# Expert outputs of two thirds of the tokens scattered straight to token order by GpSimd, in place of tile stores and 22 gathers

## The chip, the cores and the metric

The kernel runs on one core of one Trainium2 chip. The metric is the device time of one execution in microseconds (us). The times of before are three runs; beside them stands one profiled execution, from which every row below is taken.

## The reference, cut to what matters

Input `x` has 4 sequences of 1024 tokens of 128 features. The first half is a linear attention with a gated delta rule; of its scan only the last third of the outputs is used, spread so that they land on every third token:

```python
out3 = jnp.stack([z, z, o], axis=2).reshape(B, 3 * N, H, HD)
out = out3[:, -N:]
```

So 1368 tokens ("mixed") get an attention output and the other 2728 ("others") get none: their rows are known long before the scan ends. The second half is a feed-forward layer with one shared network and 16 routed experts, top 1:

```python
logits = x @ w_router.T
_, top_idx = jax.lax.top_k(logits, TOP_K)          # TOP_K = 1
mask = jax.nn.one_hot(top_idx, E, dtype=logits.dtype).sum(axis=1)
scores = jax.nn.sigmoid(logits) * mask
...
out = shared + expert_out.sum(axis=0)
```

Everything is float32.

## The kernel before, in words

The program is written engine by engine with semaphores; each engine runs its list in order, and the order of that list is the order of the work. All arrays sit in SBUF as 128 partitions; a row tile is 128 tokens. `OTHERS` has 22 row tiles and `MIXED` has 11.

**Routing.** Each token gets a slot so that tokens of one expert lie in common tiles of 128 slots: 38 tiles (19 pairs) for others, 26 tiles (13 pairs) for mixed. The scaled rows are scattered to DRAM by slot (`scatter_tile`, one indirect DMA for each row tile, issued by GpSimd), loaded back a pair of tiles at a time by SyncE, and run through the expert of each tile. For one pair `k` TensorE does `x_transposes(k)` (L2213), `gate_up` (L2219), `h_transposes` (L2226) and `down` (L2236); ScalarE does `copy_x`, `silu` (L1048), `copy_h` (L1052) and, for others, `copy_y` (L1057) into `e_y`, which has two buffers; VectorE does `gate` (L1566). TensorE's order inside pair `k` is: `gate_up(k+1)` first half, `h_transposes(k)`, `gate_up(k+1)` second half, `x_transposes(k+2)`, `down(k)`.

**Where the pairs of others run.** `RUNS[0]` is pairs 0 to 11, beside the chain; `RUNS[1]` is pairs 12 to 18, one for each scan step; `RUNS[2]` is the 13 pairs of mixed, at the end.

**The chain.** Between two scans the kernel combines 63 chunk matrices in series on VectorE: for chunk `m` a product (L1777, into `ch_pr`), then a reduction (L1782). Before each reduction GpSimd must have copied one column of chunk sums into `ch_pr` (L1342, counted by `s_cb`); with two buffers it can be at most two chunks ahead of VectorE. VectorE's gate of pair `k` stands behind chunk `36 + 3k`. On GpSimd's list the 22 scatters of others are interleaved with chunks 2 to 28, and three stores (L1321, `starts_out`) and three loads (L1331, `starts_in`) of chunk states stand behind chunks 53, 57 and 62 and at the end.

**The second scan.** Eleven steps `i`. In each, VectorE does for half `h`: `products` (L1669, reads `state` and `steps`, both SBUF), then `update`: L1683, L1686 (needs GpSimd's `decayed`), L1690 (writes `state`). GpSimd's list for a step is `decayed` of half 0 and 1 (L1159), then `qs` of half 0 and 1 (L1365, each behind the new state of its half). TensorE sums over heads (L2276, L2277, L2279) and puts the work of one pair between.

**Outputs of others before the change.** SyncE stores each pair's `e_y` by slot into DRAM `ys_others` (L585, L722). When the second scan is over GpSimd gathers these rows back by slot, 14 row tiles at once and 8 more behind the 11 scatters of mixed (L1185), and VectorE adds them to `xf` in `others_out` (L1870). The mixed pairs write straight to `out` by token: GpSimd converts the token numbers that travel with each row (`tokens`, L1376) and issues two indirect DMAs for each pair (L1394).

**SyncE's loads.** In `RUNS[0]` the load of pair `k` (L578) waits until `x_transposes(k-2)` has freed its buffer; in `RUNS[1]` there is one buffer, and the load (L718) waits for the transposes of the pair before.

Of the kernel before, what the change touches and what calls it, by code (L numbers as in the profile page):

```python
# [6 lines left out]
F32 = mybir.dt.float32  # L7
# [9 lines left out]
HD = D // H  # L17
# [55 lines left out]
def constants():  # L73
# [20 lines left out]
    parts["token_mixed"] = tokens_of(MIXED)  # L94
    parts["prefer"] = np.tile(E - np.arange(E)[None, :], (P, 1))
# [126 lines left out]
def build(nc, a, out, xs, ys, scr):  # L222

    ctx = ExitStack()
    with ctx:
# [8 lines left out]
        slots = nc.dram_tensor("slot_rows", ((MIXED.tiles + 1) * P, 2 * D + 1), F32).ap()  # L234
        out_rows = out.rearrange("b n d -> (b n) d")
# [4 lines left out]
        zeros = sb("zeros", [P, HALF])  # L240
# [6 lines left out]
        warm = sb("warm", [P, 4])  # L247

# [19 lines left out]
        ch_pr = early[:, at:at + 2 * 4 * HD * (HD + 1)].rearrange("p (b v i j) -> p b v i j", b=2, v=4, i=HD)  # L268
# [90 lines left out]
        for t in (MIXED, OTHERS):  # L359
            q = {}  # L360
            fb[t.name] = q
            if t is OTHERS:
# [8 lines left out]
                q["scaled"] = [r[:, k * D:(k + 1) * D] for r in held for k in range(2 * HALF // D)][0:t.n]  # L371
# [57 lines left out]
        assert 2 * U * (P + D) <= left.shape[1]  # L429
        e_in = left[:, 0:2 * U * D].rearrange("p (b u d) -> p b u d", b=2, u=U)  # L430
        e_xT = left[:, 2 * U * D:2 * U * (P + D)].rearrange("p (b u d) -> p b u d", b=2, u=U)
# [3 lines left out]
        e_to = sb("e_to", [P, MIXED.tiles // U, U], I32)  # L435
# [26 lines left out]
        def b_out_of(b):  # L462
# [19 lines left out]
        s_eh, s_eht, s_ehc, s_ey, s_eo, s_ew = (sem("s_e_h"), sem("s_e_h_transposed"), sem("s_e_hT"), sem("s_e_y"),  # L482
                                                sem("s_e_out"), two("s_e_written"))
        s_gat, s_fin, s_out = two("s_gathered"), sem("s_final"), sem("s_out")
# [4 lines left out]
        AHEAD = 14  # L489
        VAR_HALF = OGROUPS[1][1]  # L490
        TB = {OTHERS.name: 0, MIXED.name: OTHERS.n}
# [7 lines left out]
                Run(MIXED, 0, MIXED.tiles // U, both, ((BESIDE + 1) // 2 + both - BESIDE, BESIDE // 2))]  # L499
# [66 lines left out]
        def routed(t):  # L566
            return (xs[t.name].rearrange("(m p) d -> p m d", p=P), ys[t.name].rearrange("(m p) d -> p m d", p=P))

        def pairs_in_out(engine, run):
            x_in, y_out = routed(run.t)  # L570

            def load(i, k):

                if type(i) is not int or i + k >= 2:
                    engine.wait_ge(s_et, i + (k + run.g0 - 1))
                elif run.g0:
                    engine.wait_ge(s_et, run.g0)
                engine.dma_start(e_in[:, k % 2], x_in[:, bass.ds(i * U + (k + run.first) * U, U), :]  # L578
                             ).then_inc(s_ei[k % 2], 16)

            def pair(i, k, ahead):
                if ahead > 2:
                    load(i, k + 3)
                engine.wait_ge(s_eo, i + (k + run.g0 + 2))
                engine.dma_start(y_out[:, bass.ds(i * U + (k + run.first) * U, U), :], e_y[:, k % 2]  # L585
                             ).then_inc(s_ew[k % 2], 16)

            for k in range(3):
                load(0, k)
            over_pairs(run, pair)  # L590

        @block.sync
        def _(sp):
# [27 lines left out]
            sp.wait_ge(s_zero, 3)  # L621
# [31 lines left out]
            for b in range(B):  # L653
# [11 lines left out]
            sp.wait_ge(s_zero, 2)  # L665
            t = OTHERS
            sp.dma_start(xs[t.name].rearrange("(m p) d -> p m d", p=P),
                         zeros[:, 0:D].unsqueeze(1).to_broadcast([P, t.tiles + 1, D])).then_inc(s_xz, 16)
            sp.dma_start(ys[t.name][t.tiles * P:, :], zeros[:, 0:D]).then_inc(s_xz, 16)
            sp.wait_ge(s_zero, 5)  # L670
# [42 lines left out]
            run = RUNS[1]  # L713
            x_in, y_out = routed(run.t)

            def load_one(i):
                sp.wait_ge(s_et, i + run.g0)
                sp.dma_start(e_in[:, 0], x_in[:, bass.ds((i + run.first) * U, U), :]).then_inc(s_ei[0], 16)  # L718

            def store_one(i):  # L720
                sp.wait_ge(s_eo, i + (run.g0 + 2))
                sp.dma_start(y_out[:, bass.ds((i + run.first) * U, U), :], e_y[:, 0]).then_inc(s_ew[0], 16)  # L722

            load_one(0)
            load_one(1)
            for i in range(2, run.n):
                load_one(i)
                store_one(i - 2)
            store_one(run.n - 2)
            store_one(run.n - 1)  # L730
# [4 lines left out]
            def load_rows(k):  # L735
                b = k % DEEP
                if k >= DEEP:
                    sp.wait_ge(s_eo, k - DEEP + run.g0 + 2)
                    sp.wait_ge(s_to, k - DEEP + 1)
                sp.dma_start(e_row[:, b], x_in[:, k * U:(k + 1) * U, :]).then_inc(s_row[b], 16)  # L740
# [18 lines left out]
            for k in range(2, run.n):  # L759
                if k + 2 >= DEEP and k + 2 < run.n:  # L760
                    load_rows(k + 2)
                if k == 3:
                    sp.wait_ge(s_fin, 3)
# [4 lines left out]
            for k in (0, 1):  # L768
                sp.wait_ge(s_sent[k], 16 * U * ((run.n + 1 - k) // 2))
# [1634 lines left out]
```

## Time and profile before

| what | value |
|---|---|
| time before, median of 3 runs | 597.74 us (596.1 to 599.1) |
| the profiled execution's own time | 596.39 us |
| its span, first to last instruction | 594.6 us |
| what lies around the span | 1.79 us |
| granted TensorE clock, mean | 0.975 |
| busy: PE, DVE, ACT, POOL | 86%, 79%, 47%, 66% |

The stages, by the span's own clock: first scan until about 295 us; the chain, first beside the shared network of others (295 to 340), then beside expert pairs 0 to 11 (340 to 392); the second scan with pairs 12 to 18 (392 to about 461) and without pairs until 490; the rest of the attention output, normalisation, routing and shared network of mixed (490 to 527); the mixed pairs (527 to the end). Names: PE is TensorE, PEld its weight loads, DVE VectorE, ACT ScalarE, POOL GpSimd, SP SyncE. L-numbers are lines of the kernel before. "Idle before" in a row is idle time of that engine just before the instruction, with what ended it.

### The profile page before, as it was taken

How to read it: one execution, taken by the hardware profiler on the slowest of the kernel's cores; microseconds unless marked ns; L12 is line 12 of the kernel's file. 1: busy time of each engine (PE TensorE's matmuls, PEld its weight loads, DVE VectorE, ACT ScalarE, POOL GpSimd, SP SyncE). 2: the span in 40 equal slices, each digit the busy share in tenths (PEclk: the TensorE clock that was granted, in tenths of full speed). 3: DMA queues.
4: the chain of work that ended last, by engine and by line, in shares of the span. 5: the costliest groups of instructions: out<-in, count | busy, mean ns of one | idle time of the engine just before them, and what ended most of it. 6: DMA issues, size and time to landing. Idle time of an engine off the chain costs nothing.

```text
span 594.6 us, 7034 instructions
## 1 busy us (share of the span) xinstructions
PE 508.5 (86%) x1845; PEld 268.5 (45%) x1845; DVE 468.4 (79%) x784; ACT 277.4 (47%) x579; POOL 390.6 (66%) x402
## 2 busy tenths in 40 slices
PE   3788989999999988888878698989999998739893
PEld 2533434455455533334345455644554344425562
DVE  4699899899898989999978888669999988513331
ACT  3558554454455544422355246554644425604341
POOL 3367897869686877875778532437767767574553
PEclk9999999999999999998999989999999998979997
DMA  6910115940000079100071112410000001143440
GB/s 169 216 37 22 31 45 141 300 105 0 1 1 1 12 187 358 45 1 1 15 186 50 44 53 75 110 49 28 26 28 18 10 1 50 58 150 81 117 116 0
DMA packets 42410, 43.63 MB, mean 73 GB/s; under 512 B 4776, under 2 KB 35622, under 8 KB 41992
## 3 DMA queue, kind: packets, MB, share of 16 engines
q1 hardware_dynamic: 38212, 36.66, 23.0%
q0 software_dynamic: 3120, 6.09, 3.6%
q10 hardware_dynamic: 1040, 0.43, 0.3%
q8 instruction: 16, 0.26, 0.2%
q14 instruction: 22, 0.18, 0.1%
HBM read 24.79 MB, written 19.37 MB: 74 GB/s over the span
## 4 chain that ended last, share of the span: by engine, by line
PE 55%; DVE 17%; issue 8%; POOL 7%; ACT 7%; SPq 3%; DMA 2%; POOLq 0%; DVEq 0%; ACTq 0%
PE ps L2219 10%; DVE grown L1676 6%; PE ps L2236 5%; PE ps L2168 4%; PE ps L2169 4%; PE ps L2178 4%; POOL grown L1280 4%; PE ps L2276 3%; PE ps L2279 3%; PE ps L2277 3%; DVE ps L1710 3%; PE ps L1933 3%; PE ps L2155 2%; PE ps L2226 2%; PE ps L2143 2%
## 5 line engine op out<-in xcount | busy, mean ns | idle before, releaser
L1280 POOL TENSOR_TENSOR grown<-grown 128x512 f32<-128x512 f32 x64 | 80.6, 1268 | 55.6 <-DVE grown L1698 55.1
L1676 DVE TENSOR_TENSOR grown<-ps,steps 128x1536 f32<-128x1536 f32 x64 | 112.2, 1753 | 2.0 <-DVE ps L1710 0.5
L2168 PE MATMUL ps<-grown,cst 128*128 128x512 f32 x128 | 69.6, 626 | 17.8 <-DVE grown L1676 16.1
L2219 PE MATMUL ps<-steps 128*128 x128 | 69.2, 639 | 5.8 <-issue 5.0
L1031 ACT ACTIVATE uv<-ps 128x512 f32<-128x512 f32 x64 | 38.1, 597 | 72.6 <-DVE grown L1698 72.3
L1159 POOL TENSOR_TENSOR uv<-uv,steps 128x512 f32<-128x512 f32 x64 | 67.5, 1077 | 2.2 <-ACT uv L1031 2.2
L2169 PE MATMUL ps<-grown,cst 128*128 128x512 f32 x128 | 66.2, 599 | 0.0
L2178 PE MATMUL ps<-uv,cst 128*128 128x512 f32 x128 | 60.4, 594 | 0.5 <-POOL uv L1159 0.5
L1365 POOL TENSOR_TENSOR early<-state,qT 128x512 f32<-128x512 f32 x22 | 37.6, 1711 | 32.2 <-DVE state L1690 32.2
L1566 DVE TENSOR_TENSOR e_h<-rk,ps 128x256 f32<-128x256 f32 x64 | 25.4, 418 | 40.1 <-PE ps L2226 20.3
L1698 DVE TENSOR_TENSOR grown<-ps,steps 128x512 f32<-128x512 f32 x64 | 43.5, 680 | 6.3 <-PE ps L2168 5.9
L1710 DVE TENSOR_TENSOR ps<-ps,grown 128x512 f32<-128x512 f32 x60 | 41.6, 694 | 8.6 <-POOL grown L1280 7.6
L1704 DVE TENSOR_TENSOR ps<-ps,steps 128x512 f32<-128x512 f32 x64 | 44.2, 691 | 1.7 <-PE ps L2169 1.7
L2168 PEld LDWEIGHTS ps<-grown,cst 128*128 128x128 f32 x128 | 21.5, 191 | 50.5 <-DVE grown L1676 38.6
L1048 ACT ACTIVATE rk<-ps 128x256 f32<-128x256 f32 x64 | 23.9, 384 | 42.8 <-PE ps L2219 42.6
L1394 POOL DMA_INDIRECT out<-e_y,e_to x26 | 25.8, 991 | 24.3 <-DVE e_y L1887 20.1
L2236 PE MATMUL ps<-steps,e_hT 128*128 x256 | 36.0, 283 | 3.3 <-ACT e_hT L1052 3.3
L2169 PEld LDWEIGHTS ps<-grown,cst 128*128 128x128 f32 x128 | 24.6, 192 | 31.2 <-issue 31.2
L2178 PEld LDWEIGHTS ps<-uv,cst 128*128 128x128 f32 x128 | 24.2, 190 | 31.2 <-issue 29.7
L1342 POOL COPY early<-early 128x32 f32<-128x32 f32 x63 | 20.4, 331 | 26.5 <-DVE early L1782 26.1
L2236 PEld LDWEIGHTS ps<-steps,e_hT 128*128 128x128 f32 x256 | 31.5, 191 | 10.0 <-issue 9.0
L1097 ACT ACTIVATE uv<-steps,cst 128x128 f32<-128x128 f32 x88 | 30.6, 510 | 8.4 <-PE ps L2279 8.4
(255 smaller groups left out, 1035.9 us busy)
## 6 DMA issues: line engine op xcount, KB each, us to landing
steps<-gate_up_proj SPq DMA_DIRECT2D x1, 4096.0 KB, 15.6
slot_rows<-no_row SPq DMA_DIRECT2D x1, 3469.5 KB, 16.4
steps<-slot_rows SPq DMA_DIRECT2D x13, 257.0 KB, 3.2
xs_others<-zeros SPq DMA_DIRECT2D x1, 2496.0 KB, 10.8
steps<-xs_others SPq DMA_DIRECT2D x19, 128.0 KB, 2.2
ys_others<-e_y SPq DMA_DIRECT2D x19, 128.0 KB, 1.8
early<-chain_m SPq DMA_DIRECT2D x4, 512.0 KB, 6.1
xf<-x SPq DMA_DIRECT2D x4, 495.0 KB
```

Of the source, the lines that this page charges most:

```text
L1031: S.activation(ucopy[:, h], bank[2 * h + 1], ACT.Copy).then_inc(s_uc[h], 1)
L1159: return G.tensor_tensor(wide(dst, w), wide(src, w), per_col(tile, k, 1, h, w), ALU.mult)
L1280: G.tensor_tensor(decayed[:, h], decayed[:, h], work[:, h, 1], ALU.add).then_inc(s_add[h], 1)
L1676: V.tensor_tensor(grown[:, :, h].rearrange("p e (x w) -> p e x w", w=HD), st, per_col(tile, FF, 3, h, HD), ALU.mult).then_inc(s_prod[h], 1)
L1698: V.tensor_tensor(wide(work[:, h, 1], HD), wide(ps[h][:, 1], HD), per_col(tile_of(i), PP, 1, h, HD), ALU.mult).then_inc(s_uterm[h], 1)
L1704: V.tensor_tensor(wide(bank[2 * h], HD), wide(bank[2 * h], HD), per_col(tile_of(i), K, 1, h, HD), ALU.mult).then_inc(s_term[h], 1)
L1710: V.tensor_tensor(dst, bank[2 * h], decayed[:, h], ALU.add).then_inc(s_state[h], 1)
L2168: T.matmul(bank[2 * h + 1], c["block"], work[:, h, 1], start=True, stop=True).then_inc(s_usum[h], 1)
L2169: T.matmul(bank[2 * h], c["minus"], work[:, h, 0], start=True, stop=True).then_inc(s_red[h], 1)
L2178: T.matmul(bank[4 + h], c["ident"], vterm[:, h], start=i in (0, L1), stop=i + 1 in (L1, NT)).then_inc(s_ba[h], 1)
L2219: T.matmul(b_gu(run, b)[u], e_xT[:, b, u], gu[:, bass.ds(ex * (2 * F), 2 * F)], start=True, stop=True).then_inc(s_eg, 1)
L2236: ins = T.matmul(b_y(run, k % 2)[:, u * D:(u + 1) * D], e_hT[:, u, f * P:(f + 1) * P], dw[:, bass.ds(ex[u] * F + f * D, D)], start=(f == 0 ...
```

## The change

Each scattered row of others now carries its token number as a 129th column, as rows of mixed did before. The scatter goes to `other_rows` (slot order); `ys_others`, its stores and all gathers are gone. Behind each pair of others GpSimd converts the token numbers (`tokens(k)`) and issues two indirect DMAs (`outputs(k, u)`) that scatter `e_y` by token into DRAM `other_outputs`. SyncE loads that array back in 12 plain transfers, in the layout of `xf`. ScalarE's `copy_y` waits for these scatters (`s_sent`) rather than for stores.

On GpSimd's list, with `m` the chunk: `tokens(k)` stands at `m = 36 + 3k`, `outputs(k-1, 0)` at `37 + 3k` and `outputs(k-1, 1)` at `38 + 3k`; `outputs(8)` to `outputs(10)` and `tokens(10)`, `tokens(11)` come behind the chain, around the last loads of states; in the second scan `outputs(k-2, h)` stands behind `decayed` of half `h` (from step 2 to step 8), and `tokens(k)` between `decayed` and `qs`. The load of a pair of others now also waits for `tokens` of the pair that used the buffer. To make room, the chunk sums are copied two chunks at a time, with four buffers of products.

The core of the diff:

```diff
-        ch_pr = early[:, at:at + 2 * 4 * HD * (HD + 1)].rearrange("p (b v i j) -> p b v i j", b=2, v=4, i=HD)
+        ch_more = sb("chain_products", [P, 2 * 4 * HD * (HD + 1)])
+        ch_pr = [ap.rearrange("p (b v i j) -> p b v i j", b=2, v=4, i=HD)
+                 for ap in (early[:, at:at + 2 * 4 * HD * (HD + 1)], ch_more[:])]
...
-            for k in (0, 1):
-                sp.sem_inc(s_ew[k], 16)
-            sp.wait_ge(s_scat[OTHERS.name], 16 * OTHERS.n)
-            pairs_in_out(sp, RUNS[0])
...
+            sp.wait_ge(s_scat[OTHERS.name], 16 * OTHERS.n)
+            for k in range(OTHERS.tiles // U):
+                b = k % 2 if k < BESIDE else 0
+                if k >= 2:
+                    sp.wait_ge(s_et, k - 1 if k < BESIDE else k)
+                    sp.wait_ge(s_to, k - 1 if k < BESIDE else k)
+                sp.dma_start(e_in[:, b], other_tiles[:, k * U:(k + 1) * U, :]).then_inc(s_ei[b], 16)
+            for k in (0, 1):
+                sp.wait_ge(s_sent[k], 16 * U * RUNS[2].base[k])
+            sp.wait_ge(s_o, next(g + 1 for g, (_, end) in enumerate(OGROUPS) if back_at + OTHERS.n * D <= end * COLS))
+            for b in range(B):
+                g0 = b * C
+                sp.dma_start(back3[g0:g0 + 1, n // 3:, :, :], pairs_of(other_ys[b:b + 1, 0:ROWS - n, :])).then_inc(s_gat, 16)
...
             def copy_y(run, i, k, b, written):
                 act.wait_ge(s_ey, i + (k + run.g0 + 1))
-                act.wait_ge(s_ew[b], written)
+                if written:
+                    act.wait_ge(s_sent[b], 16 * U * written)
...
-            def gather(t, lo, hi, part):
...
+            def tokens(k):
+
+                run, b = RUNS[2], k % 2 if k < BESIDE else 0
+                if k < RUNS[2].g0:
+                    pool.wait_ge(s_ei[b], 16 * (k // 2 + 1 if k < BESIDE else RUNS[1].base[0] + k - BESIDE + 1))
+                    rows = e_in[:, b, :, D]
...
+                G.tensor_copy(e_to[:, k], rows).then_inc(s_to, 1)
+
+            def outputs(k, u):
+
+                run = next(r for r in RUNS if r.g0 <= k < r.g0 + r.n)
+                b = (k - run.g0 if run is RUNS[2] else k) % 2
+                pool.wait_ge(s_to, k + 1)
+                pool.wait_ge(s_eo, k + 2)
+                G.indirect_dma_start(out_rows if run is RUNS[2] else other_y_rows,
+                                     bass.IndirectOffsetOnAxis(ap=e_to[:, k, u:u + 1].bitcast(U32), axis=0),
+                                     e_y[:, b, u], None, bounds_check=B * N - 1, oob_is_err=False).then_inc(s_sent[b], 16)
...
+            for chunks in COPIES:
+                m, n = chunks[0], len(chunks)
                 r, i = (m - 1) // C, (m - 1) % C
                 pool.wait_ge(s_bin, 32 * (r + 1))
+                done = chunks[-1] - 4
+                if done > 0:
+                    pool.wait_ge(s_ca, done + (done - 1) // C + 1)
+                G.tensor_copy(ch_pr[m // 2 % 2][:, m % 2:m % 2 + n, :, :, HD],
+                              ch_b[r][:, :, i:i + n, :].rearrange("p v c i -> p c v i")).then_inc(s_cb, 1)
+                for m in chunks:
...
+                    k, at = divmod(m - BEGIN - PAIRS_FROM, PAIR_EVERY)
+                    if m >= BEGIN + PAIRS_FROM and at == 0:
+                        tokens(k)
+                    if k >= 1 and at == 1:
+                        outputs(k - 1, 0)
+                    if k >= 1 and at == 2:
+                        outputs(k - 1, 1)
...
             for i in range(L2):
-                tile = i + L1
+                tile, k = i + L1, BESIDE + i
                 for h in (0, 1):
                     pool.wait_ge(s_state[h], i + (first + 1))
                     pool_tt(decayed[:, h], state[:, h], tile, FF, h, 4).then_inc(s_dec[h], 1)
+                    if i == 0:
+                        outputs(BESIDE - 1, h)
+                    if 2 <= i and k - 2 < RUNS[2].g0:
+                        outputs(k - 2, h)
+                if k < RUNS[2].g0:
+                    tokens(k)
...
-            gather(OTHERS, 0, AHEAD, 0)
...
-            dve.wait_ge(s_gat[0], 16 * AHEAD)
+            dve.wait_ge(s_gat, 16 * 3 * B)
             dve.wait_ge(s_scat[MIXED.name], 16 * MIXED.n)
             others_out(0, 10)
-            others_out(10, AHEAD)
+            others_out(10, OTHERS.n)
...
-                if k == 1:
-                    dve.wait_ge(s_gat[1], 16 * (OTHERS.n - AHEAD))
-                    others_out(AHEAD, OTHERS.n)
```

Also changed: the 2.5 MB fill of the slot rows of others comes from `no_row` (129 columns) in place of `zeros`, whose memset (L1163) and tensor are gone; ScalarE copies the token numbers into the rows (4 short instructions); the 64 KB fill of the spare tile of `ys_others` is gone.

## Rows read from the trace of the kernel before

**Rows 1.** The page: the chain that ended last, shares of the span by engine.

```profile
PE 55%; DVE 17%; issue 8%; POOL 7%; ACT 7%; SPq 3%; DMA 2%; POOLq 0%; DVEq 0%; ACTq 0%
```

**Rows 2.** Stretches: length, busy us of PE, PEld, DVE, ACT, POOL, clock, DMA.

```profile
340.00:392.00 52.00, 45.81 (x218) 28.63 (x217) 39.44 (x95) 28.25 (x64) 19.56 (x40) 0.94 0.29 74
...
437.13:445.84 8.71, 8.69 (x31) 4.52 (x30) 8.24 (x11) 4.49 (x14) 6.32 (x4) 1.00 0.11 32
```

**Rows 3.** Order of time, POOL, around its gathers: start, us, instruction, [idle before].

```profile
510.84 1.00 POOL L1174 DMA_INDIRECT slot_rows<-early,slots_mixed  x1 [2.83 <-ACT early L956]
...
541.39 1.03 POOL L1394 DMA_INDIRECT out<-e_y,e_to  x1 [4.53 <-DVE e_y L1887]
...
543.71 0.22 POOL L1376 CAST e_to<-steps 128x2 int32<-128x2 f32 x1
```

**Rows 4.** Order of time, PE and DVE, start of the mixed pairs.

```profile
527.84 2.11 DVE L1870 TENSOR_TENSOR xf<-xf,early 128x1280 f32<-128x1280 f32 x2 [5.39 <-DMA slot_rows<-early,slots_mixed]
530.77 0.66 PE L2213 MATMUL ps<-cst,steps 128*128 128x128 f32 x2 [8.92 <-DMA steps<-slot_rows]
534.83 0.42 DVE L1566 TENSOR_TENSOR e_h<-rk,ps 128x256 f32<-128x256 f32 x1 [4.88 <-ACT rk L1048]
```

**Rows 5.** DMA issues: transfer, issuer, KB each, median us from issue to landing.

```profile
steps<-xs_others SPq DMA_DIRECT2D x19, 128.0 KB, 2.2
```

**Rows 6.** Three lines of POOL: ns min/median/max; then who waited (us, times).

```profile
L1342 POOL COPY early<-early x63: 239/257/502, 297.0 to 380.4; 128x32 f32<-128x32 f32 x63
...
  DVE early L1782: 4.3, 3
...
L1174 POOL DMA_INDIRECT xs_others<-grown,slots_others x8: 960/1040/1174, 300.1 to 310.1; - x8
...
L1331 POOL DMA_DIRECT2D state<-chain_s x3: 897/941/954, 372.2 to 385.3; - x3
```

**Rows 7.** Order of time, one pair in the chain and the next.

```profile
357.97 0.38 ACT L1057 ACTIVATE e_y<-ps 128x256 f32<-128x256 f32 x1 [0.53 <-PE ps L2236]
358.78 0.47 SPq L578 DMA_DIRECT2D steps<-xs_others  x1
360.97 0.45 DVE L1782 TENSOR_REDUCE early<-early 128x32 f32<-128x288 f32 x1
361.72 0.38 ACT L1057 ACTIVATE e_y<-ps 128x256 f32<-128x256 f32 x1 [0.53 <-PE ps L2236]
364.24 0.38 PE L2213 MATMUL ps<-cst,steps 128*128 128x128 f32 x2
```

**Rows 8.** Order of time, one step of the second scan, POOL, DVE, PE.

```profile
437.21 1.10 POOL L1365 TENSOR_TENSOR early<-state,qT 128x512 f32<-128x512 f32 x1 [1.72 <-DVE state L1690]
438.10 1.30 DVE L1669 TENSOR_TENSOR grown<-state,steps 128x1024 f32<-128x1024 f32 x1
438.27 3.12 POOL L1159 TENSOR_TENSOR grown<-state,steps 128x512 f32<-128x512 f32 x2
439.45 1.13 PE L2276 MATMUL ps<-grown,cst 128*128 128x512 f32 x2
442.02 1.22 DVE L1669 TENSOR_TENSOR grown<-state,steps 128x1024 f32<-128x1024 f32 x1
442.07 2.14 POOL L1365 TENSOR_TENSOR early<-state,qT 128x512 f32<-128x512 f32 x1 [0.67 <-DVE state L1690]
446.98 2.08 POOL L1159 TENSOR_TENSOR grown<-state,steps 128x512 f32<-128x512 f32 x1
```

**Rows 9.** Order of time, DVE, POOL and PE at the scan's start.

```profile
389.31 3.13 POOL L1159 TENSOR_TENSOR grown<-state,steps 128x512 f32<-128x512 f32 x2 [3.10 <-DVEq L1791]
389.53 4.00 DVE L1669 TENSOR_TENSOR grown<-state,steps 128x1024 f32<-128x1024 f32 x2
391.42 2.11 DVE L1669 TENSOR_TENSOR grown<-state,steps 128x1024 f32<-128x1024 f32 x1
...
392.88 1.12 PE L2276 MATMUL ps<-grown,cst 128*128 128x512 f32 x2 [0.47 <-ACT e_y L1057]
```

More of the change, by code:

```diff
@@ L266, in build @@
         at += HD * (C + 1) * 4
-        ch_pr = early[:, at:at + 2 * 4 * HD * (HD + 1)].rearrange("p (b v i j) -> p b v i j", b=2, v=4, i=HD)
+        ch_more = sb("chain_products", [P, 2 * 4 * HD * (HD + 1)])
+        ch_pr = [ap.rearrange("p (b v i j) -> p b v i j", b=2, v=4, i=HD)
+                 for ap in (early[:, at:at + 2 * 4 * HD * (HD + 1)], ch_more[:])]
+        COPIES = [tuple(m for m in (2 * k, 2 * k + 1) if 0 < m and (m - 1) // C == r)
+                  for k in range(C) for r in (0, 1)]
+        COPIES = [c for c in COPIES if c]
         at += 2 * 4 * HD * (HD + 1)
@@ L498, in build @@
                 Run(OTHERS, BESIDE, both - BESIDE, BESIDE, ((BESIDE + 1) // 2, BESIDE // 2)),
-                Run(MIXED, 0, MIXED.tiles // U, both, ((BESIDE + 1) // 2 + both - BESIDE, BESIDE // 2))]
+                Run(MIXED, 0, MIXED.tiles // U, both, ((both + 1) // 2, both // 2))]
         block = ctx.enter_context(nc.Block())
@@ L564, in wide @@
             return ap.rearrange("p (e x w) -> p e x w", e=1, w=w)
[L566 to L590, printed above, removed]
+        other_tiles = other_rows.rearrange("(m p) d -> p m d", p=P)
         @block.sync
@@ L1352, in _ @@
+            beside = (2 * C - 1 - BEGIN - PAIRS_FROM) // PAIR_EVERY
             starts_out(2)
+            for u in range(U):
+                outputs(beside - 1, u)
             starts_in(1, 2)
             starts_in(2, 3)
+            for k in range(beside, BESIDE):
+                if k > beside:
+                    tokens(k)
+                if k < BESIDE - 1:
+                    for u in range(U):
+                        outputs(k, u)
             pool.wait_ge(s_scat[OTHERS.name], 16 * OTHERS.n)
@@ L1383, in _ @@
                     scatter_tile(MIXED, j)
-            gather(OTHERS, AHEAD, OTHERS.n, 1)
-            tokens(0)
-            tokens(1)
-            for k in range(run.n):
-                if k + 2 < run.n:
+            tokens(run.g0)
+            tokens(run.g0 + 1)
+            for k in range(run.g0, run.g0 + run.n):
+                if k + 2 < run.g0 + run.n:
                     tokens(k + 2)
-                pool.wait_ge(s_to, k + 1)
-                pool.wait_ge(s_eo, k + run.g0 + 2)
                 for u in range(U):
-                    G.indirect_dma_start(out_rows, bass.IndirectOffsetOnAxis(ap=e_to[:, k, u:u + 1].bitcast(U32), axis=0),
-                                         e_y[:, k % 2, u], None, bounds_check=B * N - 1, oob_is_err=False
-                                         ).then_inc(s_sent[k % 2], 16)
+                    outputs(k, u)
         @block.vector
@@ L1780, in _ @@
                     dve.wait_ge(s_cm, m)
-                    dve.wait_ge(s_cb, m)
-                    V.tensor_reduce(ch_s[:, i + 1], ch_pr[:, m % 2], AX.X, ALU.add).then_inc(s_ca, 1)
+                    dve.wait_ge(s_cb, next(k + 1 for k, c in enumerate(COPIES) if m in c))
+                    V.tensor_reduce(ch_s[:, i + 1], ch_pr[m // 2 % 2][:, m % 2], AX.X, ALU.add).then_inc(s_ca, 1)
                     beside(m - BEGIN)
@@ L2211, in x_transposes @@
                 for u in range(U):
-                    row = e_row[:, k % DEEP, u, 0:D] if run.t is MIXED else e_in[:, b, u]
+                    row = e_row[:, k % DEEP, u, 0:D] if run.t is MIXED else e_in[:, b, u, 0:D]
                     ins = T.transpose(b_x[:, u * P:(u + 1) * P], row, c["ident"])
```

148 lines of the change are left out of this document (68 added, 80 removed).

## The prediction

> **What bounds the kernel now.** I read the page first: the span and the chain that ended last [rows 1]. The reader is to see that TensorE is over half of that chain and GpSimd, which gets all the new work, only 7%. Then I cut the span by stage. Two stretches matter. In the chain stage GpSimd is busy 19.56 of 52 us while TensorE works 45.81; in one step of the second scan, 8.71 us long, TensorE is busy 8.69, VectorE 8.24 and GpSimd 6.32 [rows 2]. So a step has 2.39 us free on GpSimd, 0.47 on VectorE and nothing on TensorE. Then, in order of time, the gathers and the start of the mixed pairs [rows 3, 4], one pair in the chain [rows 6, 7], one step of the scan [rows 8], and last a place where VectorE and GpSimd ran side by side [rows 9].
>
> **What is removed.** The first 14 gathers end before 508.1, and GpSimd then idles 2.83 us for ScalarE before the first scatter of mixed [rows 3]: they hold nothing up. The other 8 stand between the last scatter of mixed and GpSimd's next work that others wait for, the first scatter to `out`; that one starts at 541.39, after 4.53 us of idle time behind VectorE [rows 3]. They too are hidden. Could their transfers slow the first load of mixed rows? VectorE's row shows the last scatter landed at 527.8, and TensorE starts at 530.77 [rows 4], 3.0 us later, against 2.2 us for a load half that size [rows 5]. At best 0.7 us comes back; I take 0, since twice the bytes must cost something. The 19 stores of SyncE, the memset and the small fill wait for nothing that TensorE needs: 0. The four extra copies on ScalarE lie beside GpSimd's scatters: 0.
>
> **What moves at the end.** `others_out` now runs wholly ahead of the first gate of mixed. Fourteen tiles took 2.11 us; 22 take 3.3, from 527.84 to 531.2, and the gate comes at 534.83 behind 4.88 us of idle time [rows 4]. Hidden; without that cover it would be 1.2 us. The 12 plain loads are issued at about 492, where nothing else loads, and are wanted at 527.8: hidden, with some 30 us to spare.
>
> **What is added beside the chain.** For each pair GpSimd gets two indirect DMAs of 1.04 us and a conversion of 0.22; the copies, 0.26 to 0.50 us each, go from three to one and a half for a pair [rows 3, 6], each a little longer, 0.35 as an estimate. With five gaps of some 0.1 that is 2.1 + 0.2 + 0.5 + 0.5 = 3.3 us in a pair of 3.75 us, the distance between two `copy_y` [rows 7]. It fits, but only just, and the order matters. `outputs(2)` cannot begin before `copy_y(2)` ends at 358.35. Then come both scatters, one double copy and `tokens(4)`: about 358.35 + 3.2 = 361.6. The load of pair 6, which went out at 358.78, now goes out there. It needs 2.2 us [rows 5] and lands at 363.9; `x_transposes(6)` starts at 364.24 [rows 7]. 0.3 us remain of 5. If scatters and copy take their longest, 1.17 and 0.50 [rows 6], it comes 0.4 later still and is 0.1 late; with wider gaps, 0.3. The double copy in front of chunk 48 ends near 361.2 where VectorE wants it at 360.97 [rows 7]: 0.2 late at every second pair. I take 0.1 us for each of 9 pairs, 0.9. GpSimd also has two direct DMAs of about 0.9 [rows 6] inside the pairs, at chunks 57 and 62, of which I let 0.3 through. Sum: +1.2, bounds 0 (all cover holds) and +4 (0.3 late nine times, and 1.3 of the direct DMAs).
>
> **At the junction of chain and scan**, GpSimd issues `outputs(8)`, 2.3 us, ahead of the last two loads of states. VectorE's products, begun at 389.53, then begin at 391.8 at the latest and no longer meet `decayed`, so the first, 1.2 us long, ends at 393.0; TensorE picked it up at 392.88 [rows 9]. Hidden but for 0.1; with no cover it would be 2.3 us.
>
> **What is added in the second scan.** This is my largest term. In relative time, with 0 at the new state of half 1 (437.13): GpSimd runs `qs` of half 1 from 0.1 to 1.2, VectorE's product for half 1 ends at 2.27, and GpSimd's `decayed` of half 0, begun at 1.14, lasts 2.08 and ends at 3.22; `decayed` of half 1 takes the 1.04 that are left of the pair's 3.12 [rows 8]. VectorE's product for half 0 starts at 4.89 (442.02), with GpSimd idle until its `qs` at 4.94 (442.07). Now the scatter stands between: 3.22 + 0.13 + 1.0 = 4.35, and `decayed` of half 1 runs from 4.35 to 5.4, right across 4.89.
>
> What happens when the two meet is in the trace. A 1.2 us product that starts at 391.42, while GpSimd's second `decayed` is under way, lasts 2.11, and both products together 4.00; the first met a GpSimd instruction too [rows 9]. A 1.05 us `decayed` that meets a product lasts 2.08 [rows 8]. So each waits for the other's end rather than sharing. The Trainium skill (SBUF — State Buffer, section "SBUF: two separate sides") says that the port pair which VectorE and GpSimd share is an exclusive lock, taken for a whole instruction by whichever starts first, for a VectorE operation with two SBUF inputs. The trace agrees (2.11 for 1.2); by a proportional sharing the next sum would be less than half.
>
> The product of half 0 then starts moving at 5.4 and ends at 6.5 in place of 6.11: 0.4 us later. VectorE's updates follow in series, so the state of half 1 is 0.4 late, `qs` of half 1 starts with it and holds back the next product as before, and TensorE, which picks that product up at 439.45, 0.05 us after its end [rows 8], has no slack. So 0.4 us for a step. Pairs 12 to 18 give seven such steps: +2.8. Lower bound 0 (the phase shifts so that they don't meet); upper 0.6 a step, +4.2, if a scatter takes 1.2. GpSimd's own sum, 6.32 + 2 x 1.17 + 0.3 = 9.0, is more than 8.71, unless the `qs` of half 0, pushed out of the product's way, drops from 2.14 to the 1.10 of its twin [rows 8]; I expect it to. The load of the next pair waits for `tokens`, near 6.9, lands at 9.2 and is wanted at about 10.6: hidden.
>
> **The sum.** 1.2 + 2.8 + 0 = +4.0 on the profiled 596.39 (594.6 of span and 1.8 around it) is 600.4. The median of the runs is 1.35 above the profiled time, so the same sum on it gives 601.7; I say 601.0, between them.
>
> **Rivals.**
> A, everything is hidden. GpSimd had 32 us of idle time beside the chain's pairs and 2.39 in a step [rows 2]. If the instructions of half 1 don't meet and the loads arrive in their 0.3 us, nothing moves: 597.7. Against it: the exact placing at 4.89.
> B, faster. Before, VectorE's chain waited for a copy three times, 4.3 us in all [rows 6], since GpSimd was at most two chunks ahead; with four buffers it is up to four. If the chain, not TensorE, paces the pairs, these return, less some 0.5: 594. It decides if VectorE's part of a pair is longer than TensorE's 3.75. Against it: TensorE is busy 45.81 of 52 us there [rows 2].
> C, GpSimd becomes the bound in both places. The loop from the end of `copy_y(k)` through scatters, tokens and load to `x_transposes(k+4)`, which stands in pair `k+2`, and `copy_y(k+2)` has 0.3 us of room by the numbers above, in the 7.5 us of two pairs. If a load takes 1 us longer than its median, every pair costs 0.35, +3 and +2 for the direct DMAs and the junction; in the scan 0.6 a step, +4: 606.7.
>
> A rule of the skill stands behind C as well. It warns (same page, same section, the box on VectorE blocking DMA) that descriptors of a GpSimd DMA can't be written while VectorE holds the shared ports. Here scatters beside the chain took 0.96 to 1.17 [rows 6], those at the end 1.00 and 1.03 [rows 3]: the trace agrees by 0.2 at most.
>
> **How the numbers follow.** Chances: forecast 0.45, A 0.25, B 0.17, C 0.13. The forecast's own range is 599 to 604. For eight in ten I cut half of B and half of C: 594.5 to 606. About 0.5%, 3.0 us, is what a measurement of this kernel can tell from no change, so slower means above 600.7. Of the forecast's 0.45, 0.28 lie above it and the rest below; with C and a little of A that is 0.43 slower. Faster, below 594.8, is most of B and some of A: 0.18. The same: 0.39.
>
> **What would show it.** Right: products of half 0 (L1669) of about 1.6 rather than 1.22 in steps 2 to 8, and steps of 9.1 us there but 8.7 in step 1; `x_transposes` in the chain's pairs close behind their load; pairs of 3.8 to 3.9 us; nothing changed from 492 to 541 but GpSimd's idleness. Wrong if steps stay at 8.7, which refutes the lock's placing (A), if the pair stage gets shorter (B), or if GpSimd shows no idle time and TensorE waits for loads by more than 0.3 each time (C).

## The result and the profile after

The changed kernel takes 605.06 us (median of 10 runs, 602.86 to 607.2), the kernel before 598.13 (10 runs, 595.55 to 599.45): a ratio of 1.012, 95% interval 1.0099 to 1.0141. That is 7 us slower. In a second comparison (below) the same program took 604.79 and the ratio was 1.0093, 1.0076 to 1.0109. The profiled execution of after took 605.51 us, its span is 603.4.

The forecast was 601.0, range 594.5 to 606. Direction and range hold, and so does the mechanism in the second scan; the size doesn't. The change costs 5.7 to 6.9 us. My sum had 4.0, and 601.0 is only 3.3 above the median that I started from.

In the profile after, lines have moved: L1686 is the product (L1669 before), L1148 `decayed`, L1380 `qs`, L1184 `outputs`, L1176 `tokens`, L1046 `copy_y`, L1319 and L1329 `starts_out` and `starts_in`, L2224 `x_transposes`, L2247 `down`, L2287 the first forward of a half (the first matmuls of its sums over heads). In some experiments they are a few lines further on. First the chain that ended last, by engine:

```profile
PE 46%; DVE 24%; issue 9%; POOL 7%; ACT 6%; DMA 3%; SPq 3%; POOLq 0%; DVEq 0%; ACTq 0%
```

Against [rows 1] TensorE's share fell from 55% to 46% and VectorE's rose from 17% to 24%. GpSimd, which got all the work, is 7% in both. It sits on the path only through others. The same two stretches as in [rows 2], the second one step of the scan, now 9.20 us long (columns as there):

```profile
340.00:392.00 52.00, 45.06 (x203) 26.57 (x204) 38.07 (x95) 27.57 (x62) 30.84 (x50) 0.93 0.23 60
437.09:446.29 9.20, 8.69 (x31) 4.53 (x31) 9.03 (x11) 4.49 (x13) 8.29 (x8) 1.00 0.09 24
```

GpSimd went from 19.56 to 30.84 busy us and from 6.32 to 8.29. TensorE's work in a step is unchanged at 8.69; VectorE's rose by 0.79 though it got no instruction. One such step in order of time, POOL and DVE (answers to [rows 8]):

```profile
425.65 1.10 POOL L1380 TENSOR_TENSOR early<-state,qT 128x512 f32<-128x512 f32 x1 [0.55 <-DVE state L1707]
426.71 2.08 POOL L1148 TENSOR_TENSOR grown<-state,steps 128x512 f32<-128x512 f32 x1
428.95 1.00 POOL L1184 DMA_INDIRECT other_outputs<-e_y,e_to  x1 [0.16 <-issue]
429.97 1.11 POOL L1148 TENSOR_TENSOR grown<-state,steps 128x512 f32<-128x512 f32 x1
430.46 1.71 DVE L1686 TENSOR_TENSOR grown<-state,steps 128x1024 f32<-128x1024 f32 x1
431.25 1.80 POOL L1184 DMA_INDIRECT other_outputs<-e_y,e_to  x1 [0.17 <-issue]
433.19 1.11 POOL L1380 TENSOR_TENSOR early<-state,qT 128x512 f32<-128x512 f32 x1
```

The reader is to see the second `decayed` at 429.97, right across the product's start at 430.46. `decayed` ends at 431.08, the product 1.09 later. In [rows 8] that product lasted 1.22.

Next the end of the chain, POOL alone:

```profile
384.90 0.94 POOL L1319 DMA_DIRECT2D chain_s<-early  x1
385.72 0.31 POOL L1176 CAST e_to<-steps 128x2 int32<-128x2 f32 x1
386.53 0.89 POOL L1319 DMA_DIRECT2D chain_s<-early  x1 [0.50 <-DVE early L1802]
387.72 1.04 POOL L1184 DMA_INDIRECT other_outputs<-e_y,e_to  x1 [0.30 <-issue]
389.07 1.03 POOL L1184 DMA_INDIRECT other_outputs<-e_y,e_to  x1 [0.30 <-issue]
390.06 1.90 POOL L1329 DMA_DIRECT2D state<-chain_s  x2
...
398.86 0.22 POOL L1176 CAST e_to<-steps 128x2 int32<-128x2 f32 x1
```

and TensorE's two transposes that waited there, with the first forward between them:

```profile
388.86 0.44 PE L2224 MATMUL ps<-cst,steps 128*128 128x128 f32 x2 [1.30 <-DMA steps<-other_rows]
...
397.12 1.12 PE L2287 MATMUL ps<-grown,cst 128*128 128x512 f32 x2 [0.47 <-ACT e_y L1046]
...
401.51 0.41 PE L2224 MATMUL ps<-cst,steps 128*128 128x128 f32 x2 [1.55 <-DMA steps<-other_rows]
```

`tokens(9)`, a conversion of 0.31 us, stands behind a scatter (begun at 383.92) and a store of states and ends at 386.03. The load of pair 11 waits for it, and these loads need 2.0 to 2.7 us to land; TensorE begins at 388.86. `tokens(11)` ends at 399.08, and the load of pair 12 reaches TensorE at 401.51. These two waits are the part that I had not forecast. TensorE's weight loads, which run ahead of its matmuls, wait for a load of rows in seven earlier pairs too, by 0.41 to 0.85 us; in before they never do.

The start of the mixed pairs, DVE and PE (answers to [rows 4]):

```profile
536.34 3.16 DVE L1887 TENSOR_TENSOR xf<-xf,early 128x1280 f32<-128x1280 f32 x2 [5.41 <-DMA slot_rows<-early,slots_mixed]
539.21 0.66 PE L2224 MATMUL ps<-cst,steps 128*128 128x128 f32 x2 [8.88 <-DMA steps<-slot_rows]
543.27 0.42 DVE L1583 TENSOR_TENSOR e_h<-rk,ps 128x256 f32<-128x256 f32 x1 [3.77 <-ACT rk L1036]
```

`others_out` takes 3.16 us instead of 2.11 and is still hidden. From its start to TensorE's it is 2.87 us, before 2.93: nothing came back from the gathers.

**Where the time went, by stage.** From the order of time of each profile I took the starts of the first, the ninth and the tenth `down` of the pairs (`down(0)`, `down(8)`, `down(9)`), of TensorE's first forward of the scan, and of its first forward of half 1 in steps 2, 8 and 10. The lengths between them, in us:

| stretch | before | after | again (e1) | I had |
|---|---|---|---|---|
| `down(0)` to `down(8)`, 8 pairs | 31.49 | 32.09 | 32.16 | +0.8 |
| `down(8)` to `down(9)` | 4.34 | 5.45 | 5.88 | +0.3 (direct DMAs) |
| `down(9)` to the first forward | 7.83 | 7.94 | 7.95 | +0.1 |
| first forward to half 1 of step 2 | 20.44 | 21.58 | 21.06 | 0 ("hidden but for 0.1") |
| step 2 to step 8 | 51.29 | 54.16 | 54.19 | +2.8 |
| step 8 to step 10 | 19.05 | 19.29 | 19.30 | 0 |
| sum | 134.44 | 140.51 | 140.54 | +4.0 |

So +6.1 in both profiles. The second profile of the kernel before (e5) has 31.32, 4.30, 7.93, 20.43, 51.28 and 19.06, in sum 134.32. The spans differ by more, by 8.8 (603.4 against 594.6): 1.75 lie ahead of the pairs, where before's profile has the full granted clock and after's does not (see the last section), 0.67 between the first transposes of the pairs and `down(0)`, a stretch that took 7.70 in after but 6.98 in e1 and 7.03 in before, and 0.3 behind step 10.

### The profile page after: what moved, and what is told of

The parts are those of the page before. It is cut to its first block, busy times and chain, and to the rows that moved or that the text cites. A ratio compares the mean times of both kernels' runs of the same rounds, so it can differ in the third digit from the quotient of the medians.

```text
span 603.4 us, 7104 instructions
## 1 busy us (share of the span) xinstructions
PE 510.0 (85%) x1845; PEld 267.6 (44%) x1845; DVE 472.3 (78%) x783; ACT 278.0 (46%) x583; POOL 398.9 (66%) x406
## 4 chain that ended last, share of the span: by engine, by line
PE 46%; DVE 24%; issue 9%; POOL 7%; ACT 6%; DMA 3%; SPq 3%; POOLq 0%; DVEq 0%; ACTq 0%
PE ps L2230 8%; DVE grown L1693 6%; PE ps L2179 4%; PE ps L2247 4%; PE ps L2180 4%; PE ps L2189 4%; POOL grown L1278 3%; DVE grown L1686 3%; DVE ps L1727 3%; DVE ps L1700 3%; PE ps L1944 3%; PE ps L2166 2%; PE ps L2154 2%; PE ps L2155 2%; PE ps L2323 2%
## 5 line engine op out<-in xcount | busy, mean ns | idle before, releaser
L2179 PE MATMUL ps<-grown,cst 128*128 128x512 f32 x128 | 70.5, 633 | 18.5 <-DVE grown L1693 16.7
L1148 POOL TENSOR_TENSOR uv<-uv,steps 128x512 f32<-128x512 f32 x64 | 67.5, 1076 | 2.4 <-ACT uv L1019 2.2
L2180 PE MATMUL ps<-grown,cst 128*128 128x512 f32 x128 | 66.7, 603 | 0.0
L1184 POOL DMA_INDIRECT other_outputs<-e_y,e_to x38 | 44.3, 1166 | 15.7 <-issue 5.0
L1184 POOL DMA_INDIRECT out<-e_y,e_to x26 | 25.4, 975 | 28.6 <-DVE e_y L1901 24.3
L2247 PE MATMUL ps<-steps,e_hT 128*128 x256 | 36.1, 284 | 3.3 <-ACT e_hT L1040 3.2
L1380 POOL TENSOR_TENSOR early<-state,qT 128x512 f32<-128x512 f32 x22 | 29.4, 1338 | 14.2 <-DVE state L1707 14.1
L2247 PEld LDWEIGHTS ps<-steps,e_hT 128*128 128x128 f32 x256 | 31.6, 191 | 10.1 <-issue 8.7
```

The costliest lines, as they stand in the source:

```text
L1148: return G.tensor_tensor(wide(dst, w), wide(src, w), per_col(tile, k, 1, h, w), ALU.mult)
L1184: G.indirect_dma_start(out_rows if run is RUNS[2] else other_y_rows, bass.IndirectOffsetOnAxis(ap=e_to[:, k, u:u + 1].bitcast(U32), axis=0 ...
L2179: T.matmul(bank[2 * h + 1], c["block"], work[:, h, 1], start=True, stop=True).then_inc(s_usum[h], 1)
L2180: T.matmul(bank[2 * h], c["minus"], work[:, h, 0], start=True, stop=True).then_inc(s_red[h], 1)
L2247: ins = T.matmul(b_y(run, k % 2)[:, u * D:(u + 1) * D], e_hT[:, u, f * P:(f + 1) * P], dw[:, bass.ds(ex[u] * F + f * D, D)], start=(f == 0 ...
```

## The experiments

Each is compared with runs of the kernel before on the same chip: e1 to e4 with a median of 599.14, e5 to e8 of 597.91, e9 to e12 of 598.77.

**e1, the changed kernel once more; e5, the kernel before once more.** No edit.

> The changed kernel once more, for a second profile and a ratio on the same chip as its variants. Theory (port lock in the scan, late loads beside the chain, and a slow-clock stretch at 288 us that is chance): time about 605, 1.012 of before; scan steps 2 to 7 of 9.2 us again; the load of pair 11 and of pair 12 late again, by 1.3 and 1.6 us; TensorE's matmuls between 288 and 295 us at 0.55 us rather than 1.04, the span some 1.8 shorter than 603.4. Rival (the slow-clock stretch comes with the change): the stretch is there again and the span is 603 again.

Measured: 604.79, ratio 1.0093 (1.0076 to 1.0109). Steps 2 to 7 (from the first forward of half 1 in one to that in the next) are 9.19 or 9.20 again. The profiled span is 604.1, no shorter, and the slow-clock stretch is there again (granted clock 0.89 from 285 to 300 us), as the rival says; that it does not belong to the change, e5 and e7 show. TensorE's two late loads are there again:

```profile
388.49 0.44 PE L2224 MATMUL ps<-cst,steps 128*128 128x128 f32 x2 [1.70 <-DMA steps<-other_rows]
400.56 0.41 PE L2224 MATMUL ps<-cst,steps 128*128 128x128 f32 x2 [0.97 <-DMA steps<-other_rows]
```

> The kernel before once more, for a second profile. Theory (the slow-clock stretch ahead of the chain is chance, and comes with either kernel in some executions): the first transposes of pair 0 anywhere from 341.7 to 344, pairs of 3.8 us, steps of 8.7. Rival (it belongs to the change): 342.2 as in the first profile.

Measured: 597.83, ratio 0.999 (0.9964 to 1.0016). The first transposes of pair 0 come at 343.40, 1.2 us later than in the first profile of the same kernel, behind a granted clock of 0.89 in the same stretch. So that stretch is chance, as the theory says.

**e2, the scan's scatters behind both halves.**

```diff
                     pool_tt(decayed[:, h], state[:, h], tile, FF, h, 4).then_inc(s_dec[h], 1)
+                for h in (0, 1):
                     if i == 0:
                         outputs(BESIDE - 1, h)
```

> In each step of the second scan both scatters of outputs stand behind both halves of decayed, rather than one behind each. Theory (the port lock: the decayed of half 1 held the ports when VectorE's product of half 0 came): decayed of half 1 ends at 4.3 in a step, ahead of the product at 4.9; steps with a pair return from 9.2 to 8.7 to 8.8, 2.9 us for the whole, ratio to before 1.007. Rival (GpSimd's sum of work sets the step, whatever its order): steps stay at 9.2, ratio 1.012.

Measured: 602.44, ratio 1.0051 (1.0035 to 1.0068). In its trace, POOL and DVE in one step:

```profile
417.22 3.13 POOL L1148 TENSOR_TENSOR grown<-state,steps 128x512 f32<-128x512 f32 x2
420.50 1.00 POOL L1184 DMA_INDIRECT other_outputs<-e_y,e_to  x1 [0.15 <-issue]
...
420.96 1.23 DVE L1687 TENSOR_TENSOR grown<-state,steps 128x1024 f32<-128x1024 f32 x1
```

The product starts during a scatter and lasts 1.23 us; every step from 2 to 7 is 8.70 or 8.71. The scatter itself costs the product nothing, the `decayed` that it displaced costs 0.49. The same work in another order gave back 2.4 us by the medians (604.79 in e1). In the stretches of the table it is 3.2 against e1, 2.9 of it from step 2 to 8 and 0.2 from 8 to 10; the intervals of the two ratios are too wide to tell 2.4 from 3.2. TensorE's two waits for loads only changed their shares, 0.55 us for pair 11 (1.70 in e1) and 2.22 for pair 12 (0.97 in e1):

```profile
387.85 0.44 PE L2225 MATMUL ps<-cst,steps 128*128 128x128 f32 x2 [0.55 <-DMA steps<-other_rows]
...
401.23 0.41 PE L2225 MATMUL ps<-cst,steps 128*128 128x128 f32 x2 [2.22 <-DMA steps<-other_rows]
```

Against e1, TensorE comes to the scan 0.6 us earlier (396.17), and `tokens(11)` comes 0.6 later (398.58 against 397.97). No edit stands ahead of either, so I take this shift for chance.

**e3, four input buffers** (loads then wait for the pair four back); **e4, e2 and e3 together.**

```diff
+        EIN = 4
...
+        e_in = left[:, 0:EIN * U * (D + 1)].rearrange("p (b u d) -> p b u d", b=EIN, u=U)
+        e_xT = (wqkv[:, 0:2], wfo[:])
...
-                b = k % 2 if k < BESIDE else 0
-                if k >= 2:
-                    sp.wait_ge(s_et, k - 1 if k < BESIDE else k)
-                    sp.wait_ge(s_to, k - 1 if k < BESIDE else k)
+                b = k % EIN
+                if k >= EIN:
+                    sp.wait_ge(s_et, k - EIN + 1)
+                    sp.wait_ge(s_to, k - EIN + 1)
```

> The rows of a pair of others are loaded into four buffers rather than two (one in the scan), so that the load of pair k waits for the tokens and transposes of pair k-4; the transposed rows move to tensors of weights that are no longer used. Theory (late loads): TensorE waits for no load of others; pair 9 and step 0 are 1.3 and 1.1 us shorter, the whole 2.4 to 3, ratio 1.007. Rival (GpSimd's late copies of chunk sums, by way of VectorE, pace the pairs): the waits for loads go, but the time stays above 603, since gates come late.

> Both edits: scatters behind both halves, and four input buffers. Theory: the two gains add, 5.5 us, ratio 1.002 to 1.004 of before. Rival (they are one cause, GpSimd's load): no better than the better of the two alone.

Measured: e3 603.06, ratio 1.0063 (1.0041 to 1.0086); e4 600.87, ratio 1.0031 (1.0009 to 1.0053). The two gains add: 1.7 us for e3 and 2.4 for e2, both together 3.9, where I had expected 5.5. No transpose of the pairs of others waits for a load any more, nor does its weight load, and `down(8)` to `down(9)` is 3.89 and 3.73 (before 4.34). But the stretch from the first forward to step 2 is 22.13 in both, longer than in after. ScalarE and TensorE in e4 show why:

```profile
393.54 0.38 ACT L1048 ACTIVATE e_y<-ps 128x256 f32<-128x256 f32 x1 [2.08 <-DMA other_outputs<-e_y,e_to]
```

```profile
393.97 1.66 PE L2291 MATMUL ps<-grown,cst 128*128 128x512 f32 x2 [1.10 <-ACT e_y L1048]
395.43 1.91 PE L2292 MATMUL ps<-grown,cst 128*128 128x512 f32 x2
```

```profile
393.97:396.97 3.00, 3.00 (x4) 1.30 (x5) 0.63 (x1) 2.40 (x8) 2.38 (x4) 0.58 0.24 66
```

Two things took the late load's place. TensorE arrives earlier, so `copy_y(11)` now waits for the scatters of pair 9 to leave `e_y`, and TensorE waits 1.10 us in place of 0.47.
**e6, the double copies alone, in the kernel before** (with the third and fourth product buffer), for rival B; **e7, the kernel before without gathers.**

> One part of the change alone, on the kernel before: chunk sums copied two at a time with four buffers of products. Stores and gathers of others as before. Theory (TensorE paces the pairs, VectorE's waits for copies lie off its path): ratio 0.998 to 1.000. Rival (the prediction's case B, the chain paces the pairs): 3 us or more faster, ratio 0.994.

> The kernel before without its 22 gathers; VectorE adds the rows of others to themselves in their place, so the expert outputs of others are left out of the result. Theory (the gathers are hidden): ratio 0.999 to 1.001. Rival (they slow the first loads of mixed or hold VectorE): up to 1 us faster, 0.998.

Measured: e6 598.02, ratio 1.0004 (0.998 to 1.0029). VectorE's wait for copies is down from 4.3 us [rows 6] to 1.5 and the time is the same: TensorE paces the pairs, not the chain. B falls. e7: 598.52, ratio 1.0014 (0.9992 to 1.0037): all 22 gathers were hidden, as forecast, as far as the interval tells (at most 0.5 us came back).

**e8, the changed kernel without scatters of others; e9 with those of pairs 12 to 18 only; e10 with those of pairs 0 to 11 only.** The condition below is e8's; in e9 it is `k < BESIDE`, in e10 `BESIDE <= k < RUNS[2].g0`.

```diff
                 pool.wait_ge(s_eo, k + 2)
+                if run is not RUNS[2]:
+                    return
                 G.indirect_dma_start(...)
```

> The changed kernel without the 38 indirect DMAs of others' outputs, with tokens, waits for the copied outputs and all loads kept; the 12 plain transfers read another array, so the expert outputs of others are left out of the result. Theory (scatters put decayed in the product's way and make tokens, so loads, late): steps of 8.7, no load late, 4.5 to 5.5 us off, ratio 1.001 to 1.003. Rival (the double copies, wider rows or the waits for tokens themselves cost): 1.006 or more.

> The changed kernel without the 24 indirect DMAs of pairs 0 to 11; those of pairs 12 to 18 stay where they are. It leaves out the expert outputs of others (the loads back read other data). Theory (two separate costs that add): only the scan's term is left, steps 2 to 8 of 9.2 us in place of 8.7, +2.9 us, so 600.8 with before at 597.9, ratio 1.005; pairs beside the chain as in before and no load of a pair late. Rival (the costs are one: a late start of the scan sets how GpSimd and VectorE meet in it): the steps are 8.7 and the time is that of before, ratio 1.000.

> The changed kernel without the 14 indirect DMAs of pairs 12 to 18; those of pairs 0 to 11 stay. It leaves out the expert outputs of others. Theory: only the cost up to the first step of the scan is left, +3.5 to +4.3 us (2 to 2.5 in the pairs, 1.1 at the junction, the rest in gaps), so about 601.8, ratio 1.0065; all steps from 1 on 8.7 us. Rival (GpSimd's whole load matters, not its place): the steps stay at 9.0 or more and the ratio is over 1.009.

Measured: e8 598.43, ratio 0.9999 (0.998 to 1.0017); e9 601.0, ratio 1.0042 (1.0018 to 1.0065); e10 600.58, ratio 1.004 (1.0024 to 1.0057). So the whole loss is in the 38 indirect DMAs, together with `copy_y`'s waits for them, which e8 leaves out too. Conversions, double copies, wider rows and the 12 loads back cost nothing that shows; steps 2 to 7 of e8 are 8.7. The two groups cost about 2.5 and 2.4 us by these ratios (2.2 and 1.8 by the medians). Together that is 4.0 to 4.9 of the 5.7 to 6.9 measured for all; the intervals are too wide to say whether they add. In the one profile of each, the stretches of the table are 2.8 us longer than in before for e9 and 4.4 longer for e10, and 0.4 shorter for e8. Steps 2 to 7 of e9 are 9.19 to 9.29 and those of e10 8.69 to 8.71, so the scan's term depends on the scan's scatters alone. By its median e10 cost less than I expected, by its profile as much: 2.9 of the 4.4 us lie between the first forward and step 2. It has the chain's waits, and behind the second the lower clock again (TensorE):

```profile
385.61 0.44 PE L2226 MATMUL ps<-cst,steps 128*128 128x128 f32 x2 [0.96 <-DMA steps<-other_rows]
...
398.37 0.41 PE L2226 MATMUL ps<-cst,steps 128*128 128x128 f32 x2 [1.65 <-DMA steps<-other_rows]
399.09 1.10 PE L2289 MATMUL ps<-grown,cst 128*128 128x512 f32 x2 [0.31 <-issue]
400.02 1.79 PE L2290 MATMUL ps<-grown,cst 128*128 128x512 f32 x2
```

**e11, the changed kernel with three conversions ahead of scatters**: `tokens(9)` before `outputs(7, 0)`, and

```diff
-            for k in range(beside, BESIDE):
-                if k > beside:
-                    tokens(k)
+            for k in range(beside + 1, BESIDE):
+                tokens(k)
+            for k in range(beside, BESIDE):
                 if k < BESIDE - 1:
```

> The whole change, with one part in another order on GpSimd's list: tokens(9) ahead of outputs(7, 0) and tokens(10), tokens(11) ahead of outputs(9) and outputs(10). Theory (loads 11 and 12 are late because these small conversions stand behind scatters): the load of pair 11 goes out near 382 in place of 386 and that of pair 12 by 393 in place of 396 or later; TensorE's waits for these two loads (1.3 to 1.7 and 1.0 to 1.55 us) are gone, and about 2.5 us come back: 602.4 with before at 597.9, ratio 1.0065 in place of 1.010. Rival (GpSimd's sum of work up to the scan is what delays TensorE, by e_y and by the first states): the waits only move to another instruction, and less than 1 us comes back: ratio 1.009.

Measured: 604.35, ratio 1.0104 (1.0076 to 1.0132). The cause that I named was right and its removal gave nothing: neither of the two transposes waits for its load (in seven earlier pairs the weight load still does, by 0.34 to 0.85 us), `down(8)` to `down(9)` is 3.92, and the time is that of e1. The rival's line is there, ScalarE and then TensorE:

```profile
393.56 0.39 ACT L1046 ACTIVATE e_y<-ps 128x256 f32<-128x256 f32 x1 [2.11 <-DMA other_outputs<-e_y,e_to]
```

```profile
394.00 2.08 PE L2289 MATMUL ps<-grown,cst 128*128 128x512 f32 x2 [1.13 <-ACT e_y L1046]
395.86 1.75 PE L2290 MATMUL ps<-grown,cst 128*128 128x512 f32 x2
```

A wait of 1.13, and the third pair of forwards follows only at 397.44, 3.44 us behind the first; in before it was 1.82 (392.88 to 394.70). The stretches say it too: `down(0)` to the first forward 44.70 (after 45.48, e1 45.99), from there to step 2 22.05 (after 21.58, e1 21.06).

**e12, e4 with the six DMAs of chunk states issued by SyncE**, between its loads of pairs.

```diff
+                if k == 10:
+                    starts_out(0)
+                if k == 11:
+                    starts_in(0, 1)
+                if k == 13:
+                    starts_out(1)
+                    starts_in(1, 2)
+                if k == 14:
+                    starts_out(2)
+                    starts_in(2, 3)
```

> The version with both mends (scatters behind both halves, four input buffers), and the three stores and three loads of chunk states issued by SyncE, between its loads of pairs 9 and 14, in place of GpSimd. It takes about 5.5 us of direct DMAs off GpSimd's list, 3.7 of them at the end of the chain. Theory (what was left over before, some 0.8 us in the pairs and 1.7 at the junction, is GpSimd's list at the chain's end): most of it comes back, 598.5 with before at 597.9, ratio 1.001, TensorE's first forward of the scan at most 51.2 us behind the first transposes of the pairs. Rival (what was left is the traffic or the small fills, or SyncE's waits hold back a pair's load): ratio 1.003 or more.

Measured: 601.13, ratio 1.004 (1.0022 to 1.0059), no better than e4. The junction is mended: TensorE's wait is 0.47 again and the clock full,

```profile
394.95 1.12 PE L2292 MATMUL ps<-grown,cst 128*128 128x512 f32 x2 [0.47 <-ACT e_y L1078]
395.92 1.02 PE L2293 MATMUL ps<-grown,cst 128*128 128x512 f32 x2
```

and first forward to step 2 is 20.47, before 20.44. The scan is that of before. But `down(0)` to the first forward is 44.58 against 43.66, and nothing in these runs shows why. That accounts for 0.9 of the 2.4 us; the other 1.5 stay open. The one profile of e12 has a part of it at the pairs' start, with a lower clock (`x_transposes(0)` to `down(0)` 8.21 us at a clock of 0.60, in before 7.03 at 0.73), but this stretch also varies without the change (7.39 in e5, 7.74 in e7). No version beats the kernel before.

## Why the prediction came out as it did

**Right in mechanism and size: the scan.** I had `decayed` of half 1 from 4.35 to 5.4 after the new state of half 1, and the product blocked until it ends. The state's row ends at 425.57, so 4.35 is 429.92 and the trace has 429.97. 2.8 forecast, 2.87 and 2.9 measured. Six steps gave 0.49 or 0.44 each, not seven 0.4, because a second gap of 0.16 stands at the scatter; steps 8 to 10 added 0.24 that I had at nothing. `qs` of half 0 fell to 1.11 as I said. The product of half 1 also became longer, 1.69, which I had not: it now starts 0.6 us before `qs` ends, in before 0.2. TensorE gets it 2.32 us behind the state in both kernels, so this costs nothing. e2 shows that the placing is the cause, and e9 that it has this price without the rest.

**Right: what was hidden.** Gathers (e7), stores (e8 has neither them nor scatters, and is at 0.9999), `others_out`, the loads back, and the 0.1 us a pair beside the chain (0.6 and 0.7 in eight pairs, 0.8 forecast).

**Wrong: "of which I let 0.3 through" and "hidden but for 0.1".** These are the terms of the direct DMAs and of the junction, the step of the prediction that failed: both were sized far too small. They measured 1.1 to 1.5 (the interval from `down(8)` to `down(9)`) and 0.6 to 1.1. I asked of the junction when VectorE's first product would be ready. It was: the first forward still follows the start of `copy_y(11)` by 0.43 us, as before. I never followed `tokens(9)` and `tokens(11)`, which stand on the same list behind the same DMAs and hold back SyncE's loads. In the pairs before I had worked out just that loop and found 0.3 us of room. From 384 to 392 the list holds in addition two stores and two loads of states and a wait for VectorE, and I carried the room over instead of working it out again. My condition for rival C ("TensorE waits for loads by more than 0.3") is met at the two places, though not in each pair; in seven others only the weight loads waited so long, and those pairs cost the 0.1 us each that I had. What the late loads are worth was less than they look: e11 took both waits away and the time stayed, for a wait on `e_y` and the lower clock took their place. What fits all these runs is that GpSimd's list from 384 to 399 is too long, whichever of its items is awaited: GpSimd itself waits there only twice, 0.50 and 0.78 us, beside the gaps of 0.3 between its DMAs, and e12, which takes the DMAs of states off the list, mends the junction. A shorter time does not confirm it, since e12 is no faster than e4: this much stays open.

**Wrong by the base: the small forecast.** Of the sum of 4.0, only 3.3 were left in 601.0 against the median shown, 597.74, because I averaged two bases. The forecast should have stood at the sum on the median, 601.7. So the forecast said 3.3 us slower and the measured medians 6.9; of these 3.6, 0.7 are the base, 2.1 the terms (6.1 in the stretches against 4.0), and the rest is no larger than the two comparisons differ, 5.7 and 6.9.

**Right, and wider than I had it: who waits for whom.** The product that meets `decayed` ends 1.09 us behind it and takes 1.22 alone. The Trainium skill (SBUF — State Buffer, section "SBUF: two separate sides") has there an exclusive lock, taken for a whole instruction by a VectorE operation with two SBUF inputs; the trace agrees, by these two numbers. Of scatters held up by VectorE I had seen 0.2 us at most. After the change one that starts during the product lasts 1.80 in place of 1.00 and ends 0.9 us behind the product. The box in that section of the Trainium skill says that a VectorE operation in a two-port mode keeps GpSimd from writing descriptors. In this trace the product, a `tensor_tensor` with two SBUF inputs, held the scatter up by 0.8 us. The other way round nothing is lost: in e2 the scatter starts first and the product still takes 1.23.

## What to carry to other kernels

Moving hidden work onto an engine with free time is paid by what stands behind it on that engine's list. Work out the room anew for each place on the list, above all where other long items gather, and follow the smallest instruction there too, for a conversion of 0.2 us may be what releases a transfer that another engine waits for. And where a wait is removed by reordering, look at the next thing that the same engine owes: in e11 the wait only changed its name.

## What the runs showed of the hardware beyond that

A scatter's issue takes 1.00 us alone. When it starts during VectorE's product, it ends 0.85 to 0.88 us behind the product, and so its price depends on how much of the product was left: 1.23 us in e2, 1.80 in after, 2.00 once in e10. Even the smallest conversion has more than one price, 0.2 us and, beside the first product of the scan in after (begun at 394.37), 1.0:

```profile
394.62 1.01 POOL L1176 CAST e_to<-steps 128x2 int32<-128x2 f32 x1
```

The granted clock at one place differs from one execution to the next. The stretch at the end of the first scan, in before, in after and in e7 (the kernel before without gathers), columns as in [rows 2]:

```profile
285.00:300.00 15.00, 10.83 (x33) 4.80 (x32) 13.38 (x24) 5.98 (x13) 10.98 (x12) 1.00 0.11 36
```

```profile
285.00:300.00 15.00, 12.70 (x31) 5.50 (x29) 12.58 (x20) 4.01 (x8) 11.01 (x12) 0.77 0.10 35
```

```profile
285.00:300.00 15.00, 12.57 (x31) 5.38 (x29) 12.53 (x21) 4.36 (x8) 10.59 (x12) 0.77 0.10 35
```

1.00, 0.77 and 0.77, and 0.89 in e5, again the kernel before; 1.00 also in the changed kernel with its reordered list (e11). The first transposes of the pairs come at 342.19 in before, 343.94 in after and 343.50 in e7. So of the 1.75 us by which after is late there, e5 and e7 show 1.2 and 1.3 without the change. Two profiles alone would have put all of it down to the change.

At the scan's start the clock fell behind a wait of 1.08 to 1.13 us in all three kernels that had one (e3, e4, e11), just after one of 0.89, and stayed full behind 0.89 and 0.47 in the others. But it stayed full behind 1.30 in after as well (388.86, then 1.15 us for eight small matmuls of `down`), and a little later in the scan behind 1.55 in after and 2.22 in e2 (1.00 in both), while it fell behind 1.65 in e10 (0.67 from 399.09 to 402.09). So the length of the wait alone does not decide it, and that the wait causes the fall was not tried by itself.
